# Order of the products, weighings and norms inside the dense stages of a four-layer cross-attention kernel

### What is the reference?

```python
def _L0_ffn_ref(x, U1, V1, b1, U2, V2, b2):            # rank 32, 512 hidden
    P = x @ U1
    H = gelu(P @ V1 + b1)
    return (H @ U2) @ V2 + b2

def _L1_ffn_ref(x, W1, b1, W2, b2, scale):
    lt = x[:, 1:17]                                     # 16 token rows of each sequence
    even, odd = lt[:, ::2], lt[:, 1::2]
    m1 = (even[:, :4, :, None] * odd[:, :4, None, :]).reshape(Bx, 512, 128)
    m2 = (even[:, 4:, :, None] * odd[:, 4:, None, :]).reshape(Bx, 128, 512)
    h = gelu(x @ W1.T + scale * einsum('bsd,bhd->bsh', x, m1) + b1)
    return h @ W2.T + scale * einsum('bsh,boh->bso', h, m2) + b2

def _L2_ffn_ref(x, ...):
    x = x + attention(rms(x, n1_w))                     # features from 32 on
    xf = rms(x, n2_w)
    wts = top2_of_softmax(xf @ gate_w.T)                # 4 experts, 2 weights per token
    o0 = gelu(xf @ e0_up.T) @ e0_down.T
    o1 = silu(xf @ e1_w1.T) * (xf @ e1_w2.T) @ e1_down.T
    o2 = gelu(gelu(gelu(xf @ e2_l1.T) @ e2_l2.T) @ e2_l3.T) @ e2_l4.T
    o3 = gelu(gelu(xf @ e3_down.T) @ e3_up.T) @ e3_out.T
    moe = wts[:, 0:1] * o0 + wts[:, 1:2] * o1 + wts[:, 2:3] * o2 + wts[:, 3:4] * o3
    return x + moe                                      # features from 32 on

x = x + attention_L0(layernorm(x), ctx);  x = x + _L0_ffn_ref(layernorm(x))
x = x + attention_L1(layernorm(x), ctx);  x = x + _L1_ffn_ref(layernorm(x))
x = x + attention_L2(ctx, layernorm(x));  x = x + _L2_ffn_ref(layernorm(x))
x = x + attention_L3(ctx, layernorm(x));  x = x + experts_L3(layernorm(x))
```

### What was edited?

In L0F the turn of the next group's tokens is done a step earlier, the next group's hidden products stand between the products with `U2` and `V2`, and ScalarE copies the rank out behind the four activations. In L1F the products of the low-rank part for the next group stand between the second and the third of the four down products. In L2M VectorE weighs the first expert output ahead of the first gate product, and the second ahead of the second; the norm of the first latents comes between. Behind the last group of L0F and of L1F VectorE does the next attention's second norm ahead of the add of the last group. On GpSimd the bias additions of an attention stand between the key spreads of its first pairs, instead of ahead of them.

```diff
--- before.py
+++ after.py
@@ -482,7 +482,11 @@
                                        hm4[:, :].unsqueeze(1).unsqueeze(3).to_broadcast([P, 2, 4, S]),
                                        ALU.mult).then_inc(kx_sb, 1)
 
-                pipelined([(-1, spread)])
+                def between(t):
+                    if k in BIAS and 0 <= t < NG:
+                        bias_group(k, t)
+
+                pipelined([(-1, spread)], between)
 
             def rstd_twice(k, g, first, eps):
 
@@ -518,14 +522,17 @@
                 pool.wait_ge(c_ve, g + 1)
                 pool.tensor_tensor(rstd[:, 1, g, :], ve[:, 1, g, :], mhalf[:, 0:PPG], ALU.pow).then_inc(c_rstd, 1)
 
+            def bias_group(k, g):
+                xg = X[:, PPG * g:PPG * g + PPG, :]
+                pool.tensor_tensor(xg, xg, BR[:, BROW[k], :].unsqueeze(1).to_broadcast([P, PPG, D]),
+                                   ALU.add).then_inc(bias_sb, 1)
+
             def add_bias(k):
 
-                pool.wait_ge(br_sb, 2 if k in ATT else 1)
+                pool.wait_ge(br_sb, 1)
                 for g in range(NG):
                     pool.wait_ge(n_done, done_no(k, g))
-                    xg = X[:, PPG * g:PPG * g + PPG, :]
-                    pool.tensor_tensor(xg, xg, BR[:, BROW[k], :].unsqueeze(1).to_broadcast([P, PPG, D]),
-                                       ALU.add).then_inc(bias_sb, 1)
+                    bias_group(k, g)
 
             pool.wait_ge(consts_v, 1)
             for k in range(9):
@@ -542,10 +549,12 @@
                             rstd_twice(k, g, ve[:, 0, :, :], 0)
                         else:
                             rstd_of(k, g, 0, t)
-                if k in BIAS:
+                if k in ATT:
+                    if k in BIAS:
+                        pool.wait_ge(br_sb, 2)
+                    pairs(k)
+                elif k in BIAS:
                     add_bias(k)
-                if k in ATT:
-                    pairs(k)
                 if k == L2M:
                     for g in range(NG):
                         context_rstd(g)
@@ -768,10 +777,10 @@
                     for c in range(4):
                         act.wait_ge(h_ps, 5 * g + 2 + c)
                         act.activation(hid(g, c), PS[:, c, :], ACT.Gelu_apprx_tanh, bias=col("c_L0b1", c)).then_inc(h_sb, 1)
-                        if c == 0 and more:
+                        if c == 1 and more:
                             turn_out(k, g + 1, 0, [yTF[:, (g + 1) % 2, :]])
-                        if c == 2 and more:
-                            rank_out(g + 1)
+                    if more:
+                        rank_out(g + 1)
                     if not more:
                         project_first(L1A)
                 elif k == L1F:
@@ -1233,7 +1242,7 @@
 
             def project(k):
                 for g in range(NG):
-                    if g + 1 < NG:
+                    if g + 1 < NG and (g > 0 or k == L0A):
                         norm_ffn(k, g + 1)
                     values_out(k, g)
 
@@ -1245,6 +1254,8 @@
                         norm_ffn(L1A, 0)
                     dve.wait_ge(q2_ps, g + 1)
                     dve.tensor_copy(Qr, PS[:, 6, :]).then_inc(q2_sb, 1)
+                    if not more:
+                        norm_ffn(L1A, 1)
                     add_group(k, g)
                 if k == L1F:
                     if more:
@@ -1256,6 +1267,8 @@
                     dve.wait_ge(g_ps, g + 1)
                     dve.tensor_tensor(GM[:, :, :], PS[:, 6, :].rearrange("p (b s) -> p b s", s=S),
                                       dB[:, :].unsqueeze(2).to_broadcast([P, BPG, S]), ALU.mult).then_inc(g_sb, 1)
+                    if not more:
+                        norm_ffn(L2A, 1)
                     add_group(k, g)
                 if k == L2M:
                     dve.wait_ge(lg_ps, g + 1)
@@ -1315,15 +1328,14 @@
                         context_stats(g + 1)
                     context_norm(g)
 
-                    for n, (name, c, dst) in enumerate(MOE_CHUNKS):
-                        if name == "e1_w2":
-                            dve.wait_ge(h_ps, H_PS[L2M] + NCH * g + n + 1)
-                            dve.wait_ge(h_sb, H_SB[L2M] + NACT * g + acts_through(n))
-                            dve.tensor_tensor(Hs[:, 4 + c, :], Hs[:, 4 + c, :], PS[:, n % 4, :], ALU.mult).then_inc(h_mul, 1)
-                    if not more:
-                        norm_latents(0)
-                    dve.wait_ge(w_done, g + 1)
-                    for n, (_, e, _, _, _) in enumerate(MOE_OUTS):
+                    def gate_product(c):
+                        n = MOE_CHUNKS.index(("e1_w2", c, None))
+                        dve.wait_ge(h_ps, H_PS[L2M] + NCH * g + n + 1)
+                        dve.wait_ge(h_sb, H_SB[L2M] + NACT * g + acts_through(n))
+                        dve.tensor_tensor(Hs[:, 4 + c, :], Hs[:, 4 + c, :], PS[:, n % 4, :], ALU.mult).then_inc(h_mul, 1)
+
+                    def weighted(n):
+                        e = MOE_OUTS[n][1]
                         dve.wait_ge(oe_ps, 4 * g + n + 1)
                         for j in range(PPG):
                             o = PS[:, 4 + n % 2, P * j:P * j + P]
@@ -1334,6 +1346,16 @@
                                                                ALU.mult, ALU.add)
                         ins.then_inc(moe_sb, 1)
                         dve.wait_ge(moe_sb, 4 * g + n + 1)
+
+                    dve.wait_ge(w_done, g + 1)
+                    weighted(0)
+                    gate_product(0)
+                    if not more:
+                        norm_latents(0)
+                    weighted(1)
+                    gate_product(1)
+                    weighted(2)
+                    weighted(3)
                     dve.tensor_tensor(group(X, g), group(X, g), group(Zr, g), ALU.add).then_inc(x_part, 1)
                     dve.wait_ge(x_part, g + 1)
                     dve.tensor_tensor(group(X, g)[:, :, 32:D], group(X, g)[:, :, 32:D], moe[:, :, 32:D],
@@ -1599,6 +1621,7 @@
                 if k == L0F:
                     rank_l0f(0)
                     hidden_l0f(0)
+                    turn(k, 1, yf_tile, bank=4)
                 elif k == L1F:
                     lora_l1f(0)
                     wide_l1f(0)
@@ -1722,14 +1745,16 @@
             def group_work(k, g, more):
                 if k == L0F:
                     if more:
-                        turn(k, g + 1, yf_tile, bank=4)
                         rank_l0f(g + 1)
-                        hidden_l0f(g + 1)
                     pe.wait_ge(h_sb, 4 * g + 4)
                     for c in range(4):
                         ins = pe.matmul(PS[32 * c:32 * c + 32, 6, :], w("U2", c, 32), hid(g, c), start=True, stop=True,
                                         tile_position=(0, 32 * c))
                     ins.then_inc(q2_ps, 1)
+                    if more:
+                        hidden_l0f(g + 1)
+                    if g + 2 < NG:
+                        turn(k, g + 2, yf_tile, bank=4)
                     if not more:
                         project_first(L1A)
                     pe.wait_ge(q2_sb, g + 1)
@@ -1746,9 +1771,10 @@
                                   tile_position=(32 * c, 0)).then_inc(h_ps, 1)
                     if more:
                         turn(k, g + 1, yf_tile, bank=4)
-                        lora_l1f(g + 1)
                     pe.wait_ge(x_ready, x_after(k - 1) + g)
                     for c in range(4):
+                        if more and c == 2:
+                            lora_l1f(g + 1)
                         pe.wait_ge(h_sb, H_SB[L1F] + 4 * g + 1 + c)
                         for j in range(PPG):
                             pe.matmul(PS[:, 7, P * j:P * j + P], Hs[:, c, P * j:P * j + P], w("W2T", c),
```

### What does the profiler show before the change?

The page is one execution under the profiler, slowest core; times in us unless marked ns, Lnnn a source line. Parts: engine busy times, 40 slices in busy tenths (PEclk is TensorE's granted clock), DMA queues, the critical chain, the costliest instruction groups (busy, mean ns, idle before and its releaser), DMA issues.

```text
span 945.7 us, 24462 instructions
## 1 busy us (share of the span) xinstructions
PE 816.0 (86%) x9544; PEld 577.0 (61%) x9544; DVE 635.9 (67%) x1618; ACT 519.2 (55%) x1122; POOL 178.7 (19%) x260
## 2 busy tenths in 40 slices
PE   2789877888898897679889999879799999999998
PEld 1456524564554565446545565546588888888886
DVE  3679846896335798869846453855676766667675
ACT  0366653774223676667645544566466666666664
POOL 4322224232113228322310030300100000000000
PEclk9979999999998899979979999976899999999999
DMA  7200002000001000000010000000000000000001
GB/s 271 90 3 3 3 1 90 3 4 2 1 1 45 3 4 3 1 2 4 4 62 0 1 1 1 1 17 2 1 18 25 25 25 25 25 25 24 18 25 45
DMA packets 8900, 21.37 MB, mean 23 GB/s; under 512 B 1731, under 2 KB 6084, under 8 KB 8422
## 3 DMA queue, kind: packets, MB, share of 16 engines
q1 hardware_dynamic: 7344, 16.28, 5.4%
q10 hardware_dynamic: 1462, 3.76, 1.0%
HBM read 18.98 MB, written 1.05 MB: 21 GB/s over the span
## 4 chain that ended last, share of the span: by engine, by line
PE 69%; DVE 16%; issue 8%; ACT 5%; DMA 1%; ACTq 0%; POOL 0%; DVEq 0%; POOLq 0%
PE PS L1821 9%; PE PS L1822 9%; PE PS L1823 9%; PE PS L1662 4%; PE PS L1813 3%; PE PS L1681 3%; DVE arena L1181 3%; PE PS L1793 3%; PE PS L1796 3%; PE PS L1692 2%; DVE mx L1176 2%; PE PS L1669 2%; PE PS L1593 2%; PE PS L1754 2%; PE PS L1701 2%
## 5 line engine op out<-in xcount | busy, mean ns | idle before, releaser
L1362 DVE TENSOR_TENSOR arena<-arena,PS 128x512 f32<-128x512 f32 x128 | 88.0, 688 | 78.3 <-ACT arena L828 50.6
L835 ACT ACTIVATE HH<-arena 128x512 fp32r<-128x512 f32 x128 | 81.1, 633 | 99.1 <-DVE arena L1362 99.1
L1821 PE MATMUL PS<-XH,EH 128*128 128x512 f32 x256 | 100.5, 393 | 4.5 <-DVE XL L982 4.5
L480 POOL TENSOR_TENSOR arena<-KT,hm 128x512 f32<-128x512 f32 x64 | 66.3, 1039 | 179.7 <-PE PS L1669 131.3
L1823 PE MATMUL PS<-XH,EL 128*128 128x512 f32 x256 | 100.1, 391 | 0.0
L1822 PE MATMUL PS<-XL,EH 128*128 128x512 f32 x256 | 100.1, 391 | 0.0
L1176 DVE TENSOR_REDUCE mx<-PS 128x16 f32<-128x1024 f32 x64 | 78.3, 1224 | 31.1 <-PE PS L1669 27.0
L591 ACT ACTIVATE arena<-PS,mx 128x64 f32<-128x64 f32 x256 | 59.3, 314 | 72.1 <-DVE mx L1176 72.1
L1353 DVE TENSOR_TENSOR HL<-arena,HH 128x512 fp32r<-128x512 f32 x128 | 87.6, 684 | 0.1
L828 ACT ACTIVATE arena<-PS 128x512 f32<-128x512 f32 x128 | 74.9, 585 | 3.5 <-PE PS L1823 3.0
L1681 PE MATMUL PS<-ident,arena 128*128 128x128 f32 x512 | 74.6, 291 | 1.8 <-ACT arena L604 1.0
(11 more groups left out here) (301 smaller groups left out, 1613.7 us busy)
## 6 DMA issues: line engine op xcount, KB each, us to landing
ctx<-ctx_T_dram SPq DMA_DIRECT2D x12, 512.0 KB, 3.7
EW<-experts_dram SPq DMA_DIRECT2D x32, 192.0 KB, 2.3
W<-pack_dram ACTq DMA_DIRECT2D x1, 2882.0 KB, 14.7
X<-x_dram SPq DMA_DIRECT2D x1, 1024.0 KB, 6.6
arena<-ctx_tok_dram SPq DMA_DIRECT2D x1, 1024.0 KB, 4.7
out_dram<-X SPq DMA_DIRECT2D x4, 256.0 KB, 2.5
W<-pack_dram SPq DMA_DIRECT2D x1, 536.0 KB, 4.0
arena<-mask_qk_dram ACTq DMA_DIRECT2D x1, 512.0 KB
```

The lines of the kernel that those rows point to most:

```text
L835: act.activation(HH[:, g, :], Hf[:, g, :], ACT.Copy).then_inc(hh_sb, 1)
L1362: dve.tensor_tensor(Hf[:, g, :], sG[:, g % 2, :], PS[:, 2 + g % 2, :], ALU.mult).then_inc(hf_sb, 1)
L1821: pe.matmul(dst, wh, hi, start=start, stop=False)
```

### What were the times without the change?

| | before |
|---|---|
| median of 3 runs | 940.7 us (938.18 to 942.39) |
| profiled execution | 947.41 us, span 945.7 us |
| PE busy | 816.0 us (86%) |
| DVE busy | 635.9 us (67%) |
| ACT busy | 519.2 us (55%) |
| POOL busy | 178.7 us (19%) |

### Did it help?

The edit saved 2.6% of the run time.

| | before | after |
|---|---|---|
| median | 941.38 us (4 runs, 938.18 to 942.39) | 919.0 us (4 runs, 915.17 to 919.85) |
| span of the profiled execution | 945.7 us | 918.1 us |
| PE busy | 816.0 us | 805.8 us |

The ratio is 0.9744 with a 95% interval of 0.9705 to 0.9782: the change made the kernel faster by 22.4 us between the medians and by 27.6 us between the two profiled spans. The kernel before was timed once more than ahead of the prediction, hence 941.38 us. Its profiled execution (947.41 us) was 5 us longer than the slowest of its four timed runs, so the gains found in the traces add to more than 22.4 us; which of them hold the surplus is not known.

A forecast was written before the change was run, and what follows sets the result against it. TensorE sets the pace in the dense stages, its short waits between dependent products being winnable. 6.5 + 3.5 + 4.5 + 1.5 + 6.4 + 4.9 - 2.3 - 0.5 = 24.5 us off 940.7 gives 916 us, 8 in 10 between 907 and 926.

The forecast's parts named there:

- The step on the bias additions: Attentions: bias additions moved into the pairs on GpSimd take nothing off the path and may cost up to 1 us.
- the one on the first dense stage: First dense network: of three waits adding to 7.3 us, all but the first group's go, about 6.5 us.
- the mixture's term: Mixture: 4.5 us of waiting for the first weighing goes, plus 1.5 us from the last group's earlier turn of latents.
- Second dense stage: Second dense network: of 5.5 us waiting for token copies in four groups, three groups' waits shrink, about 3.5 us.
- Starts of the attentions: Next attentions: 6.4 us of standstill until the second norm goes, 4.9 us of clock returns, late third norm gives back 2.3.
- The forecast's case for a slower kernel: First pairs of two attentions: GpSimd additions slow VectorE 1 us a pair, 8 us, waits only move; 947 us, chance 0.02.

### Why the prediction came out right, and where steps of it were wrong

The prediction named 916 us, 24.5 us less than before; 919.0 us were measured, 22.4 us less, ratio 0.9744 (0.9705 to 0.9782), with 27.6 us between the two profiled spans. The main cause is the one it named: TensorE's waits between products that hang on each other. With the new orders inside the three dense stages alone the kernel took 922.77 us (ratio 0.9762, 0.9683 to 0.984), and by the traces these orders hold 18 of the 27.6 us. The starts of the two attentions hold 8.6 us, and 0.9 us lie elsewhere. The step on the bias additions was wrong, the one on the first dense stage only half right, and the mixture's term too small; that the total came so close is in part luck.

First dense stage: 6.5 us forecast, 6.3 found, but not where the forecast had them. It held that all of the three waits there would go but the first group's, 6.5 of 7.3 us. They fell by 4.6 us: of the 2.1 us ahead of the products that make the rank (L1565) 2.0 stayed. And a new wait of 1.4 us came ahead of the last products with `U2`, so 3.2 us are gained on waits. Two things that no term held made up for it: the hidden products took 1.14 us in place of 1.70 in three groups, 1.7 us in all, and a wait of 1.06 us of the next attention's token turn for its norm went. With the next group's hidden products between the products with `U2` and `V2`, the stretch from the first `U2` to the last `V2` fell from 23.0 to 18.4 us, and the first `U2` comes 1.7 us sooner, as the second group's hidden products are no longer ahead of it.

Second dense stage: 3.5 us forecast, 2.7 found. The wait for the token copies fell from 5.5 to 1.6 us, but a down product now waits 0.27 us in three groups for the first activation, which the low-rank products had covered (0.8 us in all).

Mixture: 4.5 us for the wait and 1.5 us for the earlier latents' norm were forecast, 9.1 us found. The term was too small by 3.1 us. Each of the first three groups became 1.6 us shorter, for a wait of 1.38 us. In the last group TensorE waited 1.81 us for the latents' norm and then 0.38 us for the weighing, and behind that the 32 products of the last two experts took 5.47 us; with the new order they take 3.74 us. The sum had no half clock in it there. It does not come each time: in a kernel with the old order and the same two waits, the one with the earlier norm and the moved bias additions alone, these products took 3.84 us. With the mixture's order alone the kernel took 936.42 us (ratio 0.9928, 0.9887 to 0.9969), and this stage was 9.3 us shorter than before by the two traces.

Starts of the attentions: the forecast had 6.4 us of standstill, in which TensorE waited for the second norm, and 4.9 us of slow clock behind it, less 2.3 us for a late third norm, in all 9.0 us; 3.8 + 4.8 = 8.6 us were found. The standstills of 3.28 and 3.11 us are gone, TensorE is busy 1.8 and 3.0 us less in these stretches as their granted clock went from 0.91 and 0.82 to 1.00, and it waits 1.29 us for the third norm each time, where 1.2 us were forecast.

The wrong step: the prediction held that the bias additions, moved behind the first key spreads on GpSimd, take nothing off the path, since the first scores wait for queries, and may cost 1 us. Moving them gains nothing by itself, but the earlier second norm is worth nothing without them. Four kernels show it, by their ratios to the kernel before, with the old order inside the dense stages in all of them:

| | bias additions ahead of the spreads | behind the first spreads |
|---|---|---|
| second norm behind the add | 1 (before) | 0.9997 (0.9958 to 1.0037) |
| second norm ahead of the add | 0.9987 (0.9952 to 1.0022) | 0.9924 (0.9879 to 0.9969) |

With the earlier second norm alone the third norm, now the late one, ran beside two bias additions of GpSimd (2.48 us) and took 3.10 us in place of 1.11. TensorE then waited 3.28 us for the third norm, as long as it had for the second (3.28 and 3.11 us), and the clock fell to 0.82 behind it. With both, that norm took 1.11 us, the wait was 1.29 us and the clock stayed at 1.00. The whole change with the bias additions left ahead of the spreads shows it too: its stretches took 18.1 and 16.3 us in place of 14.4 and 14.3. In the kernel before, the additions ran beside a norm as well (2.17 us), but that one was not waited for. The first scores do wait for queries, as the prediction said, but the queries wait for the token turn and that one for the norm; it did not ask which norm the additions would run beside once the second had moved. The total came out well because both parts were in the change, so the term of 9.0 us was paid nearly in full.

The Trainium skill, page "SBUF — State Buffer", section "Who interferes with whom", says that VectorE's `tensor_scalar` can run in a mode that needs a port pair it shares with GpSimd, and that the engine that comes second is blocked for the whole instruction. The trace agrees that the norm is held up beside the additions: the four norm instructions of a group took 1.11 us without additions and 3.10 us beside 2.48 us of them, so the norm is put off by most of the additions' length. Which of the two came first the records, which start 0.03 us apart, do not settle. Nor is it so beside each GpSimd instruction: in the kernel before, the second norm took 1.11 us although GpSimd worked out the next factors beside it (128x4 elements, 1.01 us).

The forecast's case for a slower kernel, additions on GpSimd that slow the first pairs by 1 us a pair, did not come. The pairs of the first changed attention (first to last scores) took 53.3 us with the whole change and 52.2 before, but also 53.3 with the second norm alone, where the additions had not moved, and 53.0 with the mixture alone. It goes with the clock: in the traces of the eight kernels these pairs took 52.2 to 52.6 us where their granted clock was 0.97 and 53.0 to 53.3 us where it was 0.94, and among both are kernels with the additions moved and kernels without. The 1.9 us of the last attention come and go likewise: the stretch from its first query product to the first expert product took 78.8 us before, 76.9 after, and between 72.9 and 79.1 in the six other kernels, none of which touches it; its granted clock was 0.80 before, 0.84 after and 0.89 in the shortest. What sets the clock in these two places stays open.

### What carries over to other kernels?

A wait of TensorE between dependent products can be won, up to its own length, when independent work of the next group can go between them; read it from the list of waits, and keep back what the moved work had covered. Read the list again after the change: here three waits of 1.28 us fell to nothing in the second stage but opened three of 0.27 us, and in the first stage 4.1 of 7.3 us were still there, in part ahead of another product, while other terms hid the miss in the total. Work taken from the head of a chain makes the next link the late one: look there at once for what else runs at that moment, above all GpSimd beside a VectorE instruction from SBUF to SBUF. Two parts that each showed no gain alone (0.9987 and 0.9997) were worth 0.8% of the time together (0.9924, 0.9879 to 0.9969), so a part should not be dropped because its own run shows no gain.

### What did the runs show of the hardware?

- Four norms of 128x128 on VectorE, SBUF to SBUF, take 1.11 us alone and 3.10 us while GpSimd does two additions of 128x512 (2.48 us). Beside GpSimd's work of 128x4 elements (1.01 us) they stay at 1.11 us. Value copies out of PSUM on VectorE (1.39 us a pair) ran beside GpSimd's additions in the same stretch without getting longer.
- A standstill of TensorE of 3.1 to 3.3 us was followed by the lower clock level (1.2 in place of 2.4 GHz; in nine places the queries right behind took 1.91 in place of 1.02 us) in eleven of twelve such places in six kernels: granted clock of the stretch 0.82 to 0.91. The twelfth, of 3.27 us, in the whole change with the bias additions unmoved, had 1.00. None of the four stretches with a wait of 1.29 us lost any clock.
- A wait of 1.8 us and one of 0.4 us shortly after it were followed by the lower level in three traces and not in a fourth: behind them the last 32 expert products of the mixture took 5.47, 5.47 and 5.46 us, and 3.84 us in the kernel with the earlier second norm and the moved bias additions. Without the two waits they took 3.74 us.
